# Gates that wait for the parameters alone, tap products and their copy by halves, and new orders on all five engines

## The edit

The scatter's table `choose` gets a semaphore of its own, so the gates wait only for `par`; the scatter waits for `choose`. The products of the taps run first over all groups of the first half of the coefficients, then of the second, and each half waits for its own scatter. The copy of the taps is two copies of two taps each, and the two spectra wait for one and for both. The spectral multiplications wait for the negated spectrum only ahead of their second product. All five order lists are new; in the diff they are cut to their heads, where the steps of the filter stand. The TensorE list has 70 warm-ups in place of 69. In it the forward transform `fwda0` stands ahead of `taps0`, and four warm-ups each stand before and after `tspec0`.

```diff
 SP_ORDER = """
-shift_in0 shift_in1 shift_v0 shift_in2 shift_in3 load_next1 shift_v1 shift_in4 shift_v2 shift_in5 mlp_in0 shift_v3
...
+shift_in0 shift_in1 load_next1 shift_v0 shift_in2 shift_in3 shift_v1 shift_in4 shift_in5 shift_v2 mlp_in0 shift_v3
...
 PE_ORDER = """
-warmup0 warmup1 warmup2 warmup3 warmup4 warmup5 warmup6 warmup7 warmup8 warmup9 warmup10 warmup11 warmup12 warmup13
-warmup14 warmup15 warmup16 taps0 warmup17 tspec0 fwda0 warmup18 warmup19 warmup20 tspec1 backa0 warmup21 warmup22
-warmup23 warmup24 warmup25 warmup26 warmup27 warmup28 fwdb0 tin0 warmup29 warmup30 warmup31 qproj0 kproj0 tbias0
-warmup32 tin1 fwda1 backb0 warmup33 warmup34 kproj1 tq0 qproj1 vproj0 tk0 warmup35 score0 backa1 fwdb1 tpo0 tin2 tpe0
-warmup36 warmup37 vale0 valo0 vproj1 tk1 kproj2 tq1 qproj2 tin3 score1 vproj2 backb1 warmup38 tpo1 tpe1 tout0 valo1
...
+warmup0 warmup1 warmup2 warmup3 warmup4 warmup5 warmup6 warmup7 warmup8 warmup9 warmup10 warmup11 warmup12 fwda0 taps0
+warmup13 warmup14 warmup15 warmup16 tspec0 warmup17 warmup18 warmup19 warmup20 tspec1 backa0 warmup21 warmup22
+warmup23 warmup24 warmup25 warmup26 warmup27 warmup28 warmup29 fwdb0 tin0 warmup30 warmup31 kproj0 qproj0 tbias0
+warmup32 tin1 fwda1 warmup33 warmup34 warmup35 backb0 kproj1 qproj1 tq0 vproj0 tk0 warmup36 score0 fwdb1 backa1 tpe0
+tpo0 tin2 vale0 valo0 vproj1 tk1 kproj2 qproj2 tq1 tin3 warmup37 warmup38 score1 backb1 tpo1 vproj2 tpe1 warmup39
...
 ACT_ORDER = """
-gates0 ctaps0 negown0 wqkvhi0 negnext0 hi0 sqq0 sqk0 hi1 sqk1 cq0 sqq1 ck0 cv0 expe0 expo0 cpo0 cpe0 wonehi0 hi2 ck1
...
+gates0 ctaps0 negown0 ctaps1 negnext0 wqkvhi0 hi0 wonehi0 sqk0 sqq0 hi1 sqk1 sqq1 cq0 ck0 cv0 expe0 expo0 cpe0 cpo0
...
 DVE_ORDER = """
-init0 params0 grow0 grow1 grow2 grow3 grow4 grow5 init1 factors0 scatter0 scatter1 ystat0 own0 cmula0 wqkvlo0 cadda0
-ystat1 nextspan0 init2 wqkvlo1 conva0 zstat0 cmulq0 ystat2 tables0 cmulb0 lo0 ystat3 rotq0 sumsq0 biases0 clamp0 rotk0
-lo1 cmula1 cmulq1 convb0 wqkvlo2 zstat1 cadda1 rotk1 sumsq1 maxe0 clamp1 maxo0 rotq1 conva1 zstat2 cmulb1 lo2 recip0
...
+params0 ystat0 init0 factors0 grow0 grow1 grow2 grow3 scatter0 init1 grow4 scatter1 grow5 own0 cmula0 init2 cadda0
+ystat1 ystat2 ystat3 conva0 zstat0 nextspan0 cmulq0 tables0 wqkvlo0 wqkvlo1 lo0 cmulb0 rotk0 rotq0 biases0 sumsq0 lo1
+clamp0 cmula1 cmulq1 wqkvlo2 convb0 zstat1 cadda1 rotk1 sumsq1 maxo0 clamp1 maxe0 rotq1 cmulb1 conva1 zstat2 lo2
+recip0 norm0 rotk2 sumsq2 lo3 maxo1 maxe1 clamp2 rotq2 wonelo0 convb1 recip1 norm1 zstat3 rotq3 sumsq3 clamp3 maxo2
...
 POOL_ORDER = """
-init0 pads0 pads1 power1 power2 power3 power4 power5 power6 power7 power8 pads2 pads3 yrs0 ynorm0 yrs1 ynorm1 zrs0
-znorm0 yrs2 ynorm2 carried0 caddb0 yrs3 addq0 rnorm0 addk0 scq0 sck0 ynorm3 zrs1 carried1 znorm1 addk1 rnorm1 addq1
...
+init0 power1 pads0 power2 power3 power4 power5 power6 pads1 power7 power8 yrs0 pads2 ynorm0 yrs1 pads3 ynorm1 yrs2
+zrs0 yrs3 znorm0 carried0 ynorm2 ynorm3 caddb0 addk0 addq0 rnorm0 scq0 sck0 zrs1 carried1 znorm1 addk1 rnorm1 addq1
...
@@ -242,7 +242,7 @@
             return p_v[:, :] if t == 0 else p_t[:, (t - 1) * 512:t * 512]
 
         init_done, pad_done = sem("init_done"), sem("pad_done")
-        par_in, ident_in, mask_in = (sem(n) for n in ("par_in", "ident_in", "mask_in"))
+        par_in, choose_in, ident_in, mask_in = (sem(n) for n in ("par_in", "choose_in", "ident_in", "mask_in"))
         x_in = [sem(f"x_in{c}") for c in range(PAIRED)]
         w_in = [sem(f"w_in{l}") for l in range(LAYERS)]
         rope_in, wo_in, w1_ins, w2_in, b_in = (sem(n) for n in ("rope_in", "wo_in", "w1_ins", "w2_in", "b_in"))
@@ -319,7 +319,7 @@
 
             sp.dma_start(par[:, :, :], T["par"]).then_inc(par_in, 16)
             load_x(0)
-            sp.dma_start(choose[:, :], T["choose"]).then_inc(par_in, 16)
+            sp.dma_start(choose[:, :], T["choose"]).then_inc(choose_in, 16)
             sp.dma_start(ident[:, :], T["ident"]).then_inc(ident_in, 16)
             sp.dma_start(omega[:, :], T["omega"]).then_inc(ident_in, 16)
             sp.dma_start(wave[:, :, :, :], T["wave"]).then_inc(wave_in, 16)
@@ -426,7 +426,7 @@
                 need(pe, hida_done, issued["upa"])
 
             def t_low_free():
-                need(pe, taps_copied, issued["taps"])
+                need(pe, taps_copied, 2 * issued["taps"])
                 need(pe, qt_copied, issued["tq"])
                 need(pe, even_copied, issued["tpe"])
                 need(pe, hidb_done, issued["upb"])
@@ -449,10 +449,10 @@
             def taps(s):
                 t_low_free()
                 pe.wait_ge(grown, DOUBLINGS + 1)
-                pe.wait_ge(spread_done, 2)
                 pe.wait_ge(ident_in, 16 * 2)
-                for g in range(GROUPS):
-                    for u in range(2):
+                for u in range(2):
+                    pe.wait_ge(spread_done, u + 1)
+                    for g in range(GROUPS):
                         nc.tensor.matmul(p_t[u * HALFSPAN:(u + 1) * HALFSPAN, g * TAPS * CHANNELS:(g + 1) * TAPS * CHANNELS],
                                          waves[:, g, 0:HALFSPAN], spread[:, u, g, :, :].rearrange("p a c -> p (a c)"),
                                          start=(g == 0), stop=True, skip_group_check=True)
@@ -462,7 +462,7 @@
 
             def tspec(c):
 
-                need(pe, taps_copied, 1)
+                need(pe, taps_copied, c + 1)
                 if c == 0:
                     pe.wait_ge(wave_in, 16)
                 for a in range(2):
@@ -702,7 +702,7 @@
 
                 act.wait_ge(init_done, 1)
                 nc.scalar.activation(warm[:, :], minus_half[:, 0:1], ACT.Sigmoid)
-                act.wait_ge(par_in, 16 * 2)
+                act.wait_ge(par_in, 16)
                 nc.scalar.activation(par[:, 0:2, :], par[:, 0:2, :], ACT.Sigmoid).then_inc(gate_done, 1)
 
             def wqkvhi(l):
@@ -711,8 +711,9 @@
 
             def ctaps(s):
                 need(act, taps_mm, 1)
-                nc.scalar.activation(tapsT[:, :, :].rearrange("p a (g c) -> p a g c", g=GROUPS),
-                                     p_t[:, 0:512].rearrange("p (g a c) -> p a g c", g=GROUPS, a=TAPS), ACT.Copy).then_inc(taps_copied, 1)
+                nc.scalar.activation(tapsT[:, 2 * s:2 * s + 2, :].rearrange("p a (g c) -> p a g c", g=GROUPS),
+                                     p_t[:, 0:512].rearrange("p (g a c) -> p a g c", g=GROUPS, a=TAPS)[:, 2 * s:2 * s + 2],
+                                     ACT.Copy).then_inc(taps_copied, 1)
 
             def negown(s):
                 need(act, spec_own, 1)
@@ -900,7 +901,7 @@
             def scatter(u):
 
                 need(dve, coef_done, 3)
-                dve.wait_ge(par_in, 16 * 2)
+                dve.wait_ge(choose_in, 16)
                 nc.vector.tensor_tensor(spread[:, u], coef[:, :, u, :].rearrange("p a g -> p g a").unsqueeze(3).broadcast_to([P, GROUPS, TAPS, CHANNELS]),
                                         choose[:, :].unsqueeze(1).unsqueeze(1).broadcast_to([P, GROUPS, TAPS, CHANNELS]),
                                         ALU.mult).then_inc(spread_done, 1)
@@ -919,11 +920,12 @@
                                                           p_qk[:, 512 + i * SPAN:512 + (i + 1) * SPAN], ALU.mult, ALU.add)
                 last.then_inc(spec_next, 1)
 
-            def multiply(kernel, at):
+            def multiply(kernel, at, negated):
 
                 tokens = p_v[:, :].rearrange("p (i n) -> p i n", i=2)
                 nc.vector.tensor_tensor(products[:, at, :].rearrange("p (i n) -> p i n", i=2), tokens,
                                         spectra[:, kernel, 0:1, :].broadcast_to([P, 2, SPAN]), ALU.mult)
+                need(dve, negated, 1)
                 return nc.vector.tensor_tensor(products[:, at + 1, :].rearrange("p (i n) -> p i n", i=2), tokens[:, ::-1, :],
                                                spectra[:, kernel, 2:0:-1, :], ALU.mult)
 
@@ -933,20 +935,18 @@
                 if s == 0:
                     need(dve, taps_mm, 1)
                     need(dve, spec_own, 1)
-                    need(dve, spec_neg, 1)
-                multiply(0, 0).then_inc(first_mul, 1)
+                multiply(0, 0, spec_neg).then_inc(first_mul, 1)
 
             def cmulq(s):
                 need(dve, first_mm, s + 1)
                 need(dve, carry_done, s)
                 need(dve, spec_next, 1)
-                need(dve, spec_neg_next, 1)
-                multiply(1, 2).then_inc(carry_mul, 1)
+                multiply(1, 2, spec_neg_next).then_inc(carry_mul, 1)
 
             def cmulb(s):
                 need(dve, second_mm, s + 1)
                 need(dve, first_image, s + 1)
-                multiply(0, 0).then_inc(second_mul, 1)
+                multiply(0, 0, spec_neg).then_inc(second_mul, 1)
 
             def cadda(s):
                 need(dve, first_mul, s + 1)
```

(79 more changed lines are left out.)

## The computation

```python
def ema(x, delta, alpha, beta, gamma, omega):          # x: 16 x 512 x 128
    p, a = sigmoid(delta), sigmoid(alpha)              # 128 channels x 16 states
    q = 1.0 - p * a
    k = einsum('dnl,dn->dl', p * beta * exp(arange(l) * log(q)), gamma * sqrt(1 / 16))
    out = irfft(rfft(x, 2 * l) * rfft(k, 2 * l))[..., :l]
    return out + x * omega

def layer(x, wqkv, qs, ks, wo, lg, lb, w1, b1, w2, b2):
    q, k, v = split(shift_token(x) @ wqkv)             # 8 heads x 64
    q, k = rotary_xpos(l2norm(q) * qs, l2norm(k) * ks)
    x = x + local_attention(q, k, v, window=64) @ wo
    a, g = split((layernorm(shift_token(x)) * lg + lb) @ w1 + b1)
    return x + (a * gelu(g)) @ w2 + b2

x = x + ema(layernorm(x), ...)
h = layernorm(x)
for l in range(2): h = layer(h, ...)
return x + h
```

## Baseline

| what | value |
|---|---|
| time, median of 2 runs | 258.53 us (258.2 to 258.87) |
| the profiled execution | 258.24 us, its slowest core's span 256.2 us |
| spans of the eight cores | 254.2, 255.8, 255.3, 255.4, 239.1, 237.5, 255.3, 256.2 us |
| mean granted TensorE clock | 0.87 on six cores, 0.993 and 0.997 on cores 4 and 5 |
| TensorE busy, slowest core | 247.9 us (97%), of it 40.8 us in the 138 warm-up products |
| VectorE, ScalarE, GpSimd busy | 161.2, 147.3, 168.0 us |
| chain that ended last | TensorE 94% |

### One profiled run, no edit

One profiled execution on the slowest core, in us unless ns is written; L12 is line 12 of the kernel. 1 busy time (PEld: TensorE's weight loads), 2 busy tenths in 40 slices (PEclk: granted clock), 3 DMA queues, 4 the chain that ended last, 5 costly groups with the idle time before them and its releaser, 6 DMA issues.

```text
span 256.2 us, 6781 instructions; the slowest of 8 cores (237.5 to 256.2 us)
## 1 busy us (share of the span) xinstructions
PE 247.9 (97%) x2340; PEld 193.7 (76%) x2340; DVE 161.2 (63%) x377; ACT 147.3 (58%) x330; POOL 168.0 (66%) x164
## 2 busy tenths in 40 slices
PE   8999999999999999999999999999999899969995
PEld 3578588787878697889879977698778777858763
DVE  2638676764679666587776674767588586642422
ACT  2030020664647887668668585777598867773411
POOL 2603888796759686859866974588669949940120
PEclk9998877888888888888888888888999999997999
DMA  5984000112300210102001101112001010031010
GB/s 117 259 249 147 10 3 0 29 27 112 87 3 10 50 27 3 34 20 57 0 13 42 35 0 34 27 44 49 10 5 32 13 44 3 0 88 28 13 41 20
DMA packets 13705, 11.42 MB, mean 45 GB/s; under 512 B 6845, under 2 KB 10858, under 8 KB 13674
## 3 DMA queue, kind: packets, MB, share of 16 engines
q1 hardware_dynamic: 13674, 11.00, 17.1%
HBM read 5.70 MB, written 0.52 MB: 24 GB/s over the span
## 4 chain that ended last, share of the span: by engine, by line
PE 94%; DMA 1%; ACT 1%; DVE 1%; issue 1%; SPq 0%; POOL 0%; DVEq 0%; POOLq 0%
PE p_s L446 14%; PE p_qk L399 10%; PE p_v L399 8%; PE p_qk L617 8%; PE p_small L645 7%; PE p_s L592 6%; PE p_t L399 5%; PE p_small L689 5%; PE p_v L482 4%; PE p_small L499 3%; PE p_v L636 3%; PE p_t L560 3%; PE p_t L601 3%; PE p_t L567 3%; PE p_t L608 3%; PE p_s L581 2%
## 5 line engine op out<-in xcount | busy, mean ns | idle before, releaser
L1226 POOL TENSOR_TENSOR rn<-ss,minus_half 128x16 f32<-128x16 f32 x16 | 46.6, 2910 | 7.2 <-DVE ss L1033 6.1
L446 PE MATMUL p_s<-minus_half 128*16 128x256 f32 x138 | 40.8, 431 | 0.9 <-POOL minus_half L1134 0.9
L781 ACT ACTIVATE pS<-p_s,nmax 128x128 f32<-128x128 f32 x128 | 35.7, 387 | 9.2 <-DVE nmax L1037 9.2
L1209 POOL TENSOR_TENSOR qk<-t,rn 128x512 f32<-128x512 f32 x32 | 33.6, 1069 | 1.2 <-POOL rn L1226 1.0
L399 PE MATMUL p_qk<-wqkv,hT 128*128 128x512 f32 x96 | 30.1, 442 | 0.0
L1037 DVE TENSOR_REDUCE nmax<-p_s 128x4 f32<-128x512 f32 x32 | 20.9, 686 | 14.5 <-PE p_s L592 14.5
L1199 POOL TENSOR_TENSOR t<-t 128x512 f32<-128x512 f32 x16 | 20.5, 1278 | 13.5 <-DVE t L1007 13.5
L1204 POOL TENSOR_TENSOR t<-t 128x512 f32<-128x512 f32 x16 | 20.4, 1273 | 10.9 <-DVE t L1007 10.9
L1003 DVE TENSOR_TENSOR t<-p_qk,tab 128x512 f32<-128x512 f32 x32 | 21.9, 685 | 6.4 <-ACT sq L748 3.5
L446 PEld LDWEIGHTS p_s<-minus_half 128*16 128x16 f32 x138 | 11.9, 103 | 18.3 <-issue 10.8
L617 PE MATMUL p_qk<-Vs,pT 128*64 128x65 f32 x256 | 21.4, 241 | 3.0 <-DMA Vs<-V 2.6
(11 more groups left out here) (118 smaller groups left out, 523.8 us busy)
## 6 DMA issues: line engine op xcount, KB each, us to landing
Vs<-V SPq DMA_DIRECT2D x28, 130.0 KB, 2.4
wqkv_in<-in_wqkv_dram SPq DMA_DIRECT2D x2, 768.0 KB, 6.4
w_in<-in_w_dram SPq DMA_DIRECT2D x2, 341.0 KB, 8.5
x<-in_x_dram SPq DMA_DIRECT2D x4, 128.0 KB, 10.4
wave<-in_wave_dram SPq DMA_DIRECT2D x1, 512.0 KB, 4.7
back<-in_back_dram SPq DMA_DIRECT2D x1, 512.0 KB, 5.8
tab<-in_rope_dram SPq DMA_DIRECT2D x1, 512.0 KB, 10.4
wo<-in_wo_dram SPq DMA_DIRECT2D x1, 512.0 KB, 11.0
```

Of the source, the lines that this page charges most:

```text
L446: nc.tensor.matmul(p_s[0:2 * HEADS, 512:512 + 2 * P], minus_half[:, :], minus_half[:, 0:1].broadcast_to([P, 2 * P]), start=True, stop=True)
L781: last = nc.scalar.activation(pS[:, m % 2, j, :], p_s[:, j * P:(j + 1) * P], ACT.Exp, bias=nmax[:, m % 2, j:j + 1])
L1209: return nc.gpsimd.tensor_tensor(qk[:, m % 2, cols].rearrange("p (h d) -> p h d", d=DH), t1[:, m % 2, cols].rearrange("p (h d) -> p h d", ...
L1226: nc.gpsimd.tensor_tensor(rn[:, m % 2, :], ss[:, m % 2, :], minus_half[:, :], ALU.pow).then_inc(rn_done, 1)
```

## Forecast, written ahead of the run

The prediction took the head's waits and TensorE's clock fall as bounds: 258.5 us less 1.9 us of head, with some core still falling, gives 256.6 us, range 238 to 259; all cores at full clock would give 239 us.

## Timing with the edit

The kernel now needs 5.2% less time.

The changed kernel takes 245.05 us (median of 11 runs, 244.61 to 249.69) against 258.25 us for the kernel before (10 runs beside it, 257.73 to 258.92). The medians lie 13.2 us apart. The ratio, taken from fast runs alone (without the run of 249.69 us, in which one core had a mean clock of 0.964), is 0.9483, 95% interval 0.9462 to 0.9503: 5.2% faster.

What follows compares the result with a forecast made beforehand.

Steps and rivals of the forecast that it cites:

- likeliest case: Whole kernel: some core's clock still falls, only the head gains 1.9 us: 258.5 - 1.9 = 256.6 us.
- The step that failed: TensorE's clock from about 19 us: six cores fell before, and one that still falls sets the metric.
- The case that came: TensorE's clock after the head: new order keeps all eight cores at full clock, 239 us; chance a little over four in ten.
- the warm-ups that the new order puts around the first spectrum: TensorE's head: low-density warm-ups between taps, first spectrum and forward transform spread their close row; no size given.
- The step of the head: Head up to the first back transform (21.40 us before): starts about 1.9 us earlier as gates stop waiting for `choose`.
- The sum for a kept clock: Whole kernel, all eight cores at full clock: 239.1 + 2.0 (run less span) - 1.9 = 239 us.
- The rival with a slower end, 265 us: Denser head, clock falls earlier and deeper than 0.81, new order adds stalls: 265 us; slower by over 2% 0.06.

## Afterwards

### Why the prediction was wrong in its likeliest case

**The main cause of the result.** The kernel is 13.2 us faster because TensorE's clock no longer falls to 0.81 of full speed near 19 us, where it stayed until about 179 us on six of the eight cores. What does it is one item of the new orders: the first forward transform runs ahead of the tap products instead of right behind the first spectrum. Moved in the kernel before, with nothing else but the row statistics and the norm that it waits for, it gave 244.27 us against 258.81 us, all cores at 1.00 from 8 to 32 us. Moved back alone in the changed kernel it gave 265.4 us with four cores fallen (to a mean clock below 0.89), and 263.89 us with four more warm-ups that closed a pause, with eight cores fallen in one execution and six in the other. In the seven executions of the kernel before whose cores are on record four to six cores fell each time; in the thirteen of the changed kernel none did. What in the late place takes the clock down is shown only in part: with the transform in its old place and three warm-ups between spectrum and transform no core fell in one execution and two in the other. The Trainium skill, page "TensorE: Matmul & The Clock Gate", section "Seeing it yourself", names a peak-current limit of 13/16 of the clock. The level agrees with the 0.81 of the trace. The page also says that the limit takes the whole die and holds while the load lasts, and here the trace does not agree: before, cores 6 and 7 fell while 4 and 5 on the same die kept 1.00, and core 7 was back at 1.00 from 179 us on, with TensorE busy 65.67 of the 70 us from 180 to 250 us. The changed kernel holds 1.00 on core 5 from 44 to 190 us with TensorE busy 142.35 of 146 us.

**The step that failed: that some core still falls.** The prediction took a run with at least one fallen core, 256.6 us, as the likeliest, because six cores fell before and one is enough to set the metric. None fell. The case that came, a new order that keeps the clock up, it had named and given a little over four in ten. What it missed is that the old head stood at an edge. It read six of eight as a wide margin, although two cores with the same program kept 1.00; with three warm-ups between spectrum and transform the old kernel came in at 244.63 us once and 256.52 us once. It also counted on the warm-ups that the new order puts around the first spectrum. They do not suffice: with all of them in place and the transform back behind the spectrum, the clock fell and the kernel took 263.89 to 265.4 us.

**The step of the head failed too: it was forecast 1.9 us shorter and is 2.4 us longer on core 7.** The prediction let an earlier start of the gates carry through to the first back transform. The gates did start 1.71 us sooner. But TensorE runs its listed warm-ups whether or not the taps are ready. Before, the second scatter on core 7 ended at 10.08 us and the 34 warm-up products ran to 10.95 us, so the taps (10.88 us) did not start on the scatter but on the end of the warm-ups. With the code changes under the old orders the second scatter of core 5 ended 1.50 us sooner, at 7.97 us, and the taps started at 10.27 us, behind the same 34 products, against 9.98 us before.

The changed order has 26 of these products, and there two other engines take the gain. VectorE does the row statistics first and closes the last wave at 10.06 us on core 7 (9.38 + 0.68), where before the second scatter ended at 10.08 us. And the transform, now ahead of the taps, waits for GpSimd's norm, which ends at 10.21 us (7.42 + 2.79), so that the taps start at 12.24 us.

On core 5, at full clock in both kernels, the back transform moved from 20.15 to 22.32 us, 2.2 us: the taps start 0.78 us later (10.76 against 9.98 us), for the same reason; they take 3.71 us instead of 2.06, +1.65; the warm-ups ahead of the spectrum 1.91 instead of 0.61 us, +1.30; those behind it 1.92 instead of 1.48, +0.44; the transform is gone from between, -1.95. The sum is +2.2 us. The first half of the copy of the taps ended at 15.24 us, but the spectrum started at 16.60 us, behind the four warm-ups: what the copy by halves frees, they take. The prediction named these warm-ups without adding them, and did not ask what another order of the tap products costs.

The taps were its largest miss of a size in the head: with the products alternating between the halves again, the changed kernel took 243.43 us, 1.6 us less than 245.05 us.

**The sum for a kept clock was 6 us too low.** For all cores at full clock the prediction had 239 us, starting from core 4 of the kernel before. Measured is 245.05 us. Of the 6 us, 1.9 are the gain in the head that did not come. The others can be read from core 1 of the changed kernel, its slowest after core 6. Its back transform starts at 23.59 us, on core 4 before at 20.70 us: 2.9 us. From there to the end it takes 219.9 us, core 4 before 218.4 us: 1.5 us. The three sum to 6.3 us; in the profiled executions the time less the span was 1.8 us and not 2.0, which leaves 6.1 us.

The 1.5 us go with short falls to half clock, which also show in the kernel before once its transform is early (means of 0.57 to 0.67 in 36 to 40 us on all eight cores). Core 0 of the changed kernel (clock in the third column from the right):

```profile
36.00:38.00 2.00, 2.00 (x17) 1.35 (x17) 2.00 (x6) 0.00 (x0) 2.00 (x2) 0.87 0.00 0
38.00:40.00 2.00, 2.00 (x11) 2.00 (x11) 1.71 (x3) 0.28 (x1) 1.89 (x3) 0.50 0.00 0
...
219.00:221.00 2.00, 2.00 (x18) 1.87 (x15) 0.90 (x2) 0.00 (x0) 0.00 (x0) 0.50 0.19 56
```

Cores 0, 1 and 3 of the changed kernel had such a fall both near 38 us and near 220 us, and took 219.4 to 219.9 us from the back transform to the end. The other five had one of the two, and took 217.5 to 218.1 us. The slowest core sets the metric, so the second fall counts. What sets it off no run shows.

**The rival with a slower end, 265 us, did not occur in the changed kernel,** but in the two kernels with the late transform: 265.4 and 263.89 us. On their fallen cores the clock was lost as before, and the first back transform started later: at 26.88 to 28.87 us in the first, with half clock in the head, and at 23.88 to 25.19 us in the second, against 20.42 to 21.40 us before. Both losses add up.

**The code changes alone brought nothing:** with the old orders 258.89 us against 258.81 us. The new order of the body was not needed for the gain either, as the early transform, with the old body, gave 244.27 us.

### What to carry to other kernels

Before counting waits in a kernel whose cores differ by 7% with the same program, look at the granted clock of each core and at the first microsecond in which it parts: here one list item moved by a few microseconds, with what it waits for, was worth 14.5 us, and 1.7 us of earlier gates nothing. Before taking a wait away, look at what else stands ahead of the step that should gain: a fixed row of warm-ups that ends after the wait did swallows the whole gain. Where some cores keep the clock and others lose it, the stretch just before the fall stands at an edge, and pulling one dense block out of the row, into time that warm-ups filled, is a cheap first trial. Whoever changes the loop order of small products should read their duration again, not only their count.

### What the runs showed of the hardware that was not expected

- The fall lasts far beyond its cause. With the same body, cores that fell near 19 us stayed at 0.81 until 178 to 180 us, and cores that did not fall there did nearly all of that body at 1.00. With the new code and the old orders, where four cores fell and four did not, the two groups ended at 256.7 and 240.9 us (medians): a cause at 19 us cost 16 us over the next 160.
- The order of 64 small products changes their time by a factor of 1.8: alternating between the two output halves (64 columns each) they took 2.06 us, one half after the other 3.71 us, each product alone being listed at the same 222 to 243 ns. So a product starts every 32 ns in the one order and every 58 ns in the other: neighbours that write different halves overlap more. Why, no run shows.
- Core 6 of the changed kernel stood still for 2.07 us ahead of the transform, then ran from 12 to 24 us at 0.50 and ended at 248.6 us; the others paused at most 1.37 us there and kept 1.00. The length of the pause does not decide alone: with the tap products alternating, pauses of 1.51 and 1.53 us on two cores left them at 1.00, and with the transform moved back a pause of 0.93 us was followed by 0.50. Core 6:

```profile
6.63 2.12 PE L446 MATMUL p_s<-minus_half 128*16 128x256 f32 x9
10.83 2.83 PE L482 MATMUL p_v<-x,wave 128*128 128x128 f32 x16 [2.07 <-POOL x L1158]
```

- TensorE waited in that pause for GpSimd's norm of two blocks. It took 0.88 us before and 1.67 to 2.79 us in the changed kernel, where it runs beside VectorE's waves and scatters; on core 6 it took 2.79 us and started last of all, at 7.98 us, behind the latest gates (3.45 us). By the Trainium skill, page "SBUF — State Buffer", section "Who interferes with whom", a VectorE instruction with two SBUF inputs contends with a GpSimd instruction that reads SBUF. The trace agrees in that both VectorE steps have two such inputs, and in that the norm took 0.87 to 0.88 us in the kernel before with the early transform, where it ran between the last wave and the first scatter; the two products of coefficients beside it then took 0.79 us instead of 0.53. No run took the steps apart.
